# Input statistics folded into the first stage, the first layer's weights loaded in three portions, edge tables on ScalarE, TensorE warm-ups in two pauses

### Which function is being tuned?

```python
def _gn(v, G=16, eps=1e-05):                 # statistics over 2 channels x 64 x 64
    ...
    return ((g - m) / jnp.sqrt(s + eps)).reshape(v.shape)

x = x + _L0_conv_ref(_gn(x), L0_conv_weights_r, L0_conv_weights_i)   # 4 blocks of 8 x 16 modes of an FFT, mixed over channels
x = x + _L1_conv_ref(_gn(x), L1_conv_gain)   # 8 x 8 patches: DFT, mask, scaled by an edge strength (Sobel of the channel mean)
x = x + _L2_conv_ref(_gn(x), L2_conv_weight) # 5 x 5 convolution, reflected edges
x = x + _L3_conv_ref(_gn(x), L3_conv_weights)# full-size FFT convolution
```

### What was edited?

- The statistics matmul, the square root and the small chain for the input's scale and shift, and the search for the largest weight of layer 2 (`find_power`), run inside the first stage; the `stats_stage("n0")` block is gone, and ScalarE's square root runs once at the first stage's start.
- Layer 0's weights are issued in three portions on the same queue: block 0 where all four were, blocks 1 and 2 after group 0's xb loads, block 3 after group 1's.
- TensorE gets 32 extra transposes at the end of `l0_inverse_stage`, 12 in the statistics stage n1 and 40 at the end of `l2_stage`; at the start of `l1_edge_stage` 4 in place of 16. Their results are not used.
- In `l1_edge_stage` the mask's matmul comes ahead of the channel means, and ScalarE makes the masked tables (md) and one of the two squares.

The core of the diff:

```diff
-    def keep_warm(self, pe, n):
+    def keep_warm(self, pe, n, bank=7):
         for _ in range(n):
-            pe.transpose(self.psum[7][:, 0:P], self.ident[:], self.ident[:])
+            pe.transpose(self.psum[bank][:, 0:P], self.ident[:], self.ident[:])
...
@@ -232,13 +232,12 @@
                                  ALU.mult, ALU.add).then_inc(step, 1)
         dve.wait_ge(step, at + NCH + 2)
-    def stats_stage(self, name, loads=(), copies=()):
-
-
-
-
...
-                act.wait_ge(read, 4)
-                act.activation(self.sd[:], self.var[:], ACT.Sqrt, bias=self.eps[:, 0:1]).then_inc(deviation, 1)
+                norm.root(act)
             @block.vector
             def _(dve):
-                dve.wait_ge(summed, 1)
...
+        self.pr = pr
+        self.summed, self.read, self.deviation, self.done, self.rooted = (pr.sem(f"{name}_{x}") for x in (
+            "sum", "var", "dev", "norm", "rooted"))
+
+    def sum_pairs(self, pe):
+
+        pr = self.pr
+        pe.matmul(pr.psum[0][:, 0:2 * Q], pr.pair[:], pr.st[:].rearrange("p q t -> p (q t)"),
+                  start=True, stop=True).then_inc(self.summed, 1)
+
+    def root(self, act):
+
+        pr = self.pr
+        act.wait_ge(self.read, 4)
+        act.activation(pr.sd[:], pr.var[:], ACT.Sqrt, bias=pr.eps[:, 0:1]).then_inc(self.deviation, 1)
+
+    def scales(self, dve):
+
+        pr, gm, read = self.pr, self.pr.gm, self.read
+        dve.wait_ge(self.summed, 1)
+        dve.tensor_copy(gm[:].rearrange("p q t -> p (q t)"), pr.psum[0][:, 0:2 * Q]).then_inc(read, 1)
+        dve.wait_ge(read, 1)
+        dve.tensor_tensor(pr.var[:], gm[:, :, 0], gm[:, :, 0], ALU.mult).then_inc(read, 1)
+        dve.wait_ge(read, 2)
+        dve.tensor_tensor(pr.var[:], gm[:, :, 1], pr.var[:], ALU.subtract).then_inc(read, 1)
+        dve.wait_ge(read, 3)
+        dve.tensor_scalar(pr.var[:], pr.var[:], 0.0, None, ALU.max).then_inc(read, 1)
+        dve.wait_ge(self.deviation, 1)
+        dve.reciprocal(pr.rstd[:], pr.sd[:]).then_inc(self.done, 1)
+        dve.wait_ge(self.done, 1)
+        dve.scalar_tensor_tensor(pr.shift[:], gm[:, :, 0], -1.0, pr.rstd[:], ALU.mult, ALU.mult)
...
@@ -406,6 +432,12 @@
                 tile(tiles - 1, 1, tiles // 2 - 1)
                 for u in range(4):
                     transform_columns(tiles - 1, 1, u)
+                    if u == 0:
+                        filt.turn_largest(pe)
+                    if u == 1:
+                        filt.spread_largest(pe)
+                        pe.wait_ge(step, (NCH + 2) * Q)
+                        norm.sum_pairs(pe)
             @block.vector
             def _(dve):
@@ -440,26 +472,40 @@
                                                     ).then_inc(rows_read, 1)
                     pr.group_stats(dve, i, step)
                 filt.find_largest(dve)
+                filt.find_power(dve)
+                dve.wait_ge(eps, 2)
+                norm.scales(dve)
             @block.scalar
             def _(act):
                 act.sem_inc(made_read, START)
+                act.wait_ge(eps, 1)
+                act.activation(pr.sd[:, 0:1], pr.eps[:, 0:1], ACT.Sqrt, bias=pr.eps[:, 0:1]).then_inc(norm.rooted, 1)
                 for p in range(2):
                     act.sem_inc(stored[p], START)
-                with act.Fori(0, tiles // 2) as i:
+
+                def tile(i, p, last):
+
+                    n = 2 * i + p
+                    act.wait_ge(stored[p], START + 32 * i)
+                    for u in range(4):
+                        act.wait_ge(made, START + 4 * n + u + 1)
+                        for j in range(2):
+                            c = act.copy(spec[p][:, 2 * u:2 * u + 2, :, j:IB:2].rearrange("p f t m k -> p f m t k"),
+                                         ps[4 + 2 * (u % 2) + j][:].rearrange("p (f m t k) -> p f m t k", f=2, m=2, t=2))
+                        c.then_inc(made_read, 1)
+                        if last and u == 2:
+                            norm.root(act)
+                    act.wait_ge(made_read, START + 4 * n + 4)
+                    for part in range(2):
+                        act.dma_start(pr.kf[:, part, :, n, :].rearrange("s p n -> p s n"),
+                                      spec[p][:, :, part].rearrange("p s o k -> p s (o k)")).then_inc(stored[p], 16)
+
+                with act.Fori(0, tiles // 2 - 1) as i:
                     for p in range(2):
-                        n = 2 * i + p
-                        act.wait_ge(stored[p], START + 32 * i)
-                        for u in range(4):
-                            act.wait_ge(made, START + 4 * n + u + 1)
-                            for j in range(2):
-                                c = act.copy(spec[p][:, 2 * u:2 * u + 2, :, j:IB:2].rearrange("p f t m k -> p f m t k"),
-                                             ps[4 + 2 * (u % 2) + j][:].rearrange("p (f m t k) -> p f m t k", f=2, m=2, t=2))
-                            c.then_inc(made_read, 1)
-                        act.wait_ge(made_read, START + 4 * n + 4)
-                        for part in range(2):
-                            act.dma_start(pr.kf[:, part, :, n, :].rearrange("s p n -> p s n"),
...
@@ -687,11 +733,14 @@
             def _(sp):
                 for p in range(2):
                     sp.wait_ge(pr.kf_stored[p], START + 16 * (C // IB))
-                for w in range(4):
+                def load_weights(w):
+
                     for part, n in enumerate(("L0_conv_weights_r", "L0_conv_weights_i")):
                         to = (w % 2 * 2 + part) * C
                         sp.dma_start(wb[to:to + C, w // 2].rearrange("p o x y -> p (o x y)"),
                                      pr.ins[n][w].rearrange("i o x y -> i (o x y)")).then_inc(w_loaded, 16)
+
+                load_weights(0)
                 for q in range(Q - 1):
                     sp.wait_ge(negated, S * q + S)
                     for k in range(4):
@@ -705,10 +754,11 @@
                         sp.dma_start(xb[to:to + 2 * C, w // 2, q, :, 0:n].rearrange("c k x r b -> c k (x r b)"),
                                      pr.xf[q].rearrange("t c k n -> (t c) k n")[
                                          :, :, L0_OFF[w] * 2 * IB:(L0_OFF[w] + n) * 2 * IB]).then_inc(xb_loaded, 16)
+                    for w in ((1, 2), (3,), ())[q]:
+                        load_weights(w)
             @block.tensor
             def _(pe):
-                filt.spread_largest(pe)
                 fwd.products(pe)
             def last_group(eng, copy, pieces):
@@ -739,7 +789,6 @@
...
@@ -1070,6 +1119,8 @@
                                 m = pe.matmul(ps[4 * (c % 2) + q][:, h * N:(h + 1) * N], t[at, r, ROWS * c + h],
                                               mw[at, r * N:(r + 1) * N], start=r == 0, stop=r == 1)
                     m.then_inc(pixels, 1)
+                pe.wait_ge(added, Q * (NCH - 1))
+                pr.keep_warm(pe, 32, 0)
...
@@ -1156,7 +1207,16 @@
             @block.scalar
             def _(act):
-                act.wait_ge(seq, 10)
+                act.wait_ge(mask, 1)
+                act.activation(mk[:, 0:1], ps[4][:, 0:1], ACT.Relu).then_inc(mats, 1)
+                act.wait_ge(mats, 1)
+                act.activation(mk[:, 1:2], mk[:, 0:1], ACT.Copy, scale=high_mask[:, 0:1]).then_inc(mats, 1)
+                act.wait_ge(mats, 2)
+                for t in range(2):
+                    act.activation(md[:, t, :], dft[:], ACT.Copy, scale=mk[:, t:t + 1]).then_inc(mats, 1)
+                act.wait_ge(seq, 5)
+                act.activation(g1[:], g1[:], ACT.Square).then_inc(squared, 1)
+                act.wait_ge(seq, 8)
                 act.activation(g1[:], g2[:], ACT.Sqrt, bias=sq_eps[:, 0:1]).then_inc(root, 1)
                 act.wait_ge(spread, 1)
                 for q in range(Q // 2):
@@ -1164,7 +1224,9 @@
             @block.tensor
             def _(pe):
-                pr.keep_warm(pe, 16)
+                pr.keep_warm(pe, 4)
+                pe.wait_ge(gained, 16)
+                pe.matmul(ps[4][:, 0:1], band[:], gain[:], start=True, stop=True).then_inc(mask, 1)
                 order = [2 * g + k for k in range(2) for g in range(PS // 2)]
                 def mean(q, s, to, of):
...
@@ -1193,17 +1255,15 @@
                                      start=q == 0, stop=q == Q - 1)
                 last.then_inc(meant, 1)
-                pe.wait_ge(gained, 16)
-                pe.matmul(ps[4][:, 0:1], band[:], gain[:], start=True, stop=True).then_inc(mask, 1)
                 pe.wait_ge(mats, 4)
                 pe.matmul(ps[5][:, 0:2 * P], dft[:], md[:].rearrange("p t n -> p (t n)"), start=True,
                           stop=True).then_inc(mask, 1)
-                pe.wait_ge(seq, 11)
+                pe.wait_ge(seq, 9)
                 for s in range(PS):
                     last = pe.matmul(ps[2][0:B, s * PS:(s + 1) * PS], pick[:, B * s:B * s + B], es[:],
```

(79 more changed lines are left out.)

### Where does the old version spend its time?

One profiled execution on the slowest core, in us unless ns is written; L12 is line 12 of the kernel. 1 busy time (PEld: TensorE's weight loads), 2 busy tenths in 40 slices (PEclk: granted clock), 3 DMA queues, 4 the chain that ended last, 5 costly groups with the idle time before them and its releaser, 6 DMA issues. The chain is left out here.

```text
span 827.7 us, 27667 instructions
## 1 busy us (share of the span) xinstructions
PE 719.3 (87%) x11809; PEld 607.2 (73%) x11809; DVE 567.8 (69%) x1197; ACT 439.4 (53%) x775; POOL 133.9 (16%) x135
## 2 busy tenths in 40 slices
PE   8899997883678476996799999994999899989996
PEld 8899997883667445885344444443999799989996
DVE  4765662887529835987787676766877588856455
ACT  0233234786555103884699999001677888874200
POOL 0000000442000001994013223101631000000000
PEclk9899998997969775997999999996999999999998
DMA  9699996966020000000000000001000135520047
GB/s 352 252 333 307 365 288 204 203 137 136 4 61 3 2 1 1 2 2 1 1 2 2 2 1 2 2 2 64 40 3 2 59 148 204 211 94 1 2 155 257
DMA packets 47187, 80.77 MB, mean 98 GB/s; under 512 B 19426, under 2 KB 37736, under 8 KB 43512
## 3 DMA queue, kind: packets, MB, share of 16 engines
q1 hardware_dynamic: 30456, 62.65, 23.2%
q10 hardware_dynamic: 16640, 16.78, 6.1%
HBM read 50.91 MB, written 27.92 MB: 95 GB/s over the span
## 5 line engine op out<-in xcount | busy, mean ns | idle before, releaser
L1697 DVE SCALAR_TENSOR_TENSOR X<-bank,c_power,X 32x512 f32 x128 | 96.7, 756 | 36.5 <-PE bank L1647 32.9
L456 ACT COPY ks_spec<-bank 128x512 f32<-128x512 f32 x64 | 34.4, 589 | 90.8 <-PE bank L372 90.8
L1841 PE MATMUL bank<-m_xp,m_kf 128*32 128x64 f32 x2048 | 79.4, 241 | 3.5 <-DVE m_xp L1816 2.2
L1841 PEld LDWEIGHTS bank<-m_xp,m_kf 128*32 128x32 f32 x2048 | 78.3, 171 | 4.7 <-issue 4.4
L604 POOL TENSOR_SCALAR f_src<-X,rstd,shift 128x512 f32<-128x512 f32 x52 | 40.4, 780 | 228.3 <-POOLq L243 194.4
L1603 ACT ACTIVATE c_r<-X,c_nrm 32x1024 f32 (+1 forms) x56 | 75.0, 1340 | 2.4 <-DVE c_nrm L1671 1.1
L436 DVE COPY ks_rows<-bank 128x512 f32<-128x512 f32 x64 | 43.9, 686 | 40.4 <-PE bank L358 39.2
L372 PE MATMUL bank<-ks_fh,ks_rows 64*128 64x128 f32 x1152 | 69.0, 277 | 0.0
L372 PEld LDWEIGHTS bank<-ks_fh,ks_rows 64*128 64x128 f32 x1152 | 67.1, 192 | 0.0
L358 PE MATMUL bank<-ks_fw,ks_src 64*128 64x64 f32 x1024 | 61.9, 277 | 3.2 <-DVE ks_rows L439 2.6
L221 DVE BATCH_NORM_STATS2 bn<-X 128x6 f32 (+1 forms) x96 | 59.6, 681 | 6.9 <-DMA X<-in_x 5.6
(11 more groups left out here) (197 smaller groups left out, 1713.0 us busy)
## 6 DMA issues: line engine op xcount, KB each, us to landing
kf<-ks_spec ACTq DMA_DIRECT2D x16, 1024.0 KB, 9.0
m_kf<-kf SPq DMA_DIRECT2D x8, 2048.0 KB, 7.4
ks_src<-in_L_conv_weights SPq DMA_DIRECT2D x14, 1024.0 KB, 7.5
X<-in_x SPq DMA_DIRECT2D x4, 2048.0 KB, 12.9
out_y<-X SPq DMA_DIRECT2D x32, 256.0 KB, 2.6
xf<-l_y SPq DMA_DIRECT2D x12, 224.0 KB, 3.7
ks_src<-in_L_conv_weights SPq DMA_DIRECT2D x4, 512.0 KB, 5.2
l_wb<-in_L_conv_weights_r SPq DMA_DIRECT2D x4, 512.0 KB, 11.6
```

The lines of the kernel that those rows point to most:

```text
L456: c = act.copy(spec[p][:, 2 * u:2 * u + 2, :, j:IB:2].rearrange("p f t m k -> p f m t k"), ps[4 + 2 * (u % 2) + j][:].rearrange("p (f m t ...
L1697: dve.scalar_tensor_tensor(x, of.rearrange("p (y x) -> p y x", x=HN), filt.power[at, 2:3], x, ALU.mult, ALU.add).then_inc(added, 1)
L1841: last = pe.matmul(ps[4 * half + m // 8][at:at + C, m % 8 * N:(m % 8 + 1) * N], kf[p][:, j, :, H * half + m], xp[half][:, j, m].rearrange( ...
```

### How long did it take before?

| what | before |
|---|---|
| median of 3 runs (lowest to highest) | 833.39 us (831.66 to 835.65) |
| the profiled execution: its own time, its span | 829.45 us, 827.7 us |
| busy share of TensorE, VectorE, ScalarE, GpSimd | 87%, 69%, 53%, 16% |
| mean granted TensorE clock | 0.931 |
| last copy of the first stage's spectra out of PSUM ends | 136.5 us |
| the first weights' transfer of layer 0 is issued | 144.3 us |
| `l0_mix_stage`'s matmuls run | 204.7 to 227.9 us |
| last VectorE operation of `l0_inverse_stage` ends | 288.5 us |
| `l1_edge_stage`, by its first and last rows | 291.5 to 322.0 us |

### Faster or slower?

Change in run time: +0.92%.

The changed kernel took 843.04 us (median of 20 runs, 835.88 to 854.86), the kernel before 835.99 us on the same chips. The ratio is 1.0092, with a 95% interval of 1.0058 to 1.0126. Ten more runs beside other runs of the kernel before gave 1.0065 (1.0032 to 1.0098). The change makes the kernel slower by 0.65 to 0.9%, 5.5 to 7.7 us. Medians are over all runs, while the ratios leave out the executions of either kernel that fell in a second, slower state of the chip.

What follows compares the result with a forecast made beforehand. The prediction took the last xb load, delayed behind layer 0's weights in the queue, to bound the mixing's start. Sum: 833.4 + 10 (late mixing) - 4 (edge stage 3.5, layer 3 0.5) = 839.5 us, range 832 to 846.

Steps and rivals of the forecast that it cites:

- 14.6 us of weight traffic: Queue before layer 0's mixing: three of four MB stand ahead of the last store; gaps hide only 2 to 4 us.
- The way named for the other side: Small xb packets let weights pass beside them, the 3.5 us stay gained, end at 826 us; faster by over 0.5%: 0.17.
- 8 us late, up to 13 if nothing hides: Layer 0's mixing starts near 204.7 - 3.5 + 11.5 = 212.7 us or later; the sum takes 10.
- The first stage: Statistics stage and weight search gone, added matmuls cost some 0.4 us: the forward transform runs 3.5 us earlier.
- The edge stage: Channel means about 1 us sooner, 1.1 from full clock, VectorE's chain loses 0.69 and 0.6: 3.5 us together.
- Layer 3's warmer start: A warmer start of layer 3 may give 0.5 us.
- The transposes: The extra transposes fit in VectorE's statistics tails; no cost of their own in the sum.

### Why was the prediction right, and where its steps were off?

**The main cause.** The forecast was 839.5 us, slower by 0.7%, because three of the four MB of layer 0's weights were moved from a stretch where the DMA engines had room into the one that decides when the mixing starts. That is what the runs show. From group 0's first store of transformed x to the first mixing matmul it is 35.0 us in the kernel before and 48.3 and 49.1 in the two traces of the changed one, 13.3 and 14.1 more. Putting all weights back to one place, with the rest of the change kept, brought it to 37.1 us and the median from 843.04 to 835.6 us; adding only the three portions to the kernel before brought it to 50.1 us and the time to 1.0234 (1.0141 to 1.0328). In the second trace the stores of group 1 took 14.8 us in place of 6.0, behind 2 MB of weights, and those of group 2 took 10.0 in place of 5.7, behind 1 MB.

**Why it costs so nearly in full.** The forecast took 14.6 us of weight traffic at 215 GB/s, let 2 to 4 us of it hide in gaps, and so extended the chain by some 11.5 us. Measured were 13.3 and 14.1 us: only 1.3 and 0.5 us of the 14.6 were hidden. What stayed idle was the stretch of 160 to 176 us, at a share of 0.33 in the changed kernel, and there nothing was issued. The way named for the other side was that weights pass beside the small packets, for 826 us. It falls with the measured 13.3 us, and a second queue does not help either: with the portions issued from ScalarE's queue the distance was 47.3 us.

**A slip in the forecast's sum.** It puts the mixing 8 us late, up to 13 if nothing hides, and takes 10. The 8 follows from its terms (11.5 less 3.5), the 13 does not: 14.6 less 3.5 is 11.1. Counted from the first stage's last row matmul, the mixing started 7.4 and 9.8 us late in the two traces. The 10 of the sum is thus above what both show. The chain cost 1.8 and 2.6 us more than the 11.5, and the transform, which got 2.4 and 0.8 us shorter without having been forecast to, gave a part of it back.

**The first stage.** Forecast: the transform starts 3.5 us sooner, 3.9 from the stage and the search that are gone, less 0.4 for three more matmuls. Measured were 3.5 us, but by luck, from two terms that were both off. The tail grew by 1.2 us (11.7 us from the last row matmul to the last column matmul before, 12.9 after), where the added matmuls' own work had been put at 0.4. The gap from there to the first transposes shrank by 4.7 us (8.4 to 3.7) in place of 3.9: the pause was now 2.63 us, and the warm-ups ran at a granted clock of 1.00, 0.95 us in place of 1.75 at 0.50.

**A step that was missing: what the portions give back.** With all weights together, the three traces that have the new first stage show TensorE in a wait of 1.8, 2.2 and 3.0 us early in the transform, which no semaphore explains, and after the two longer ones the granted clock fell (0.89 on average from 160 to 176 us, 1.00 in the second trace of the change); with portions the longest such wait is 0.4 to 0.7 us, in the two traces of the change and in the run with two queues. From the last row matmul to group 0's first store it is 46.2 us before, 43.7 to 44.6 with the new first stage and weights together, and 40.4, 41.6 and 41.9 in the three traces with the new first stage and portions. So the portions free 2 to 4 us of the transform there. Added alone to the kernel before, which has no such long wait (0.7 us at most), they free 1.2. That instructions are fetched over the same 16 engines would fit (the profile has a queue of the kind "instruction"), but is argued, not shown.

**The edge stage.** Forecast 3.5 us, measured 3.2 in the second trace of the change and 0.9 in the first: from the last addition ahead of it to the first filter matmul behind it 40.8 us before, 37.7 and 40.0 after. In the second trace 0.9 us is the earlier start of the means, 1.0 their 8.85 in place of 9.81 us, and 1.3 VectorE's chain. In the first the means took 10.72 us, at an average clock of 0.82: VectorE's 1.3 us were there, and what the warm-ups should have brought was not. Of four traces with these warm-ups two have their gain and two have not.

**Layer 3's warmer start.** Forecast 0.5 us, measured under 0.1: 94.6 us from layer 2's last addition to layer 3's first mixing matmul in both kernels (second trace of the change).

**The transposes.** The forecast had all of them in statistics tails. The 32 stand at the end of the kernel, where they warm nothing. They ended 1.5 us ahead of the end in the trace of 836.7 us; in the trace of 852.2 us, at the lower clock, they ended 0.2 us ahead of it and cost 1.0 us.

**The sum.** Second trace: start of the transform -3.5, transform -2.4, chain of the queue +13.3, mixing itself +1.3 (23.0 to 24.3 us), edge stage -3.2: +5.5 us. First trace: -3.5, -0.8, +14.1, +1.3 and -0.9: +10.2 us. The two ratios stand for 5.5 and 7.7. In the trace of 836.7 us the first stage was also 3.3 us late before any of this; with that it gives 8.8 of the 9.0 us between the traces. The mixing's 1.3 us were not foreseen and are not explained: 24.3 to 25.1 us in five traces with the new first stage, 23.3 in the one with two queues and with portions alone. That the forecast of +6 us came so near is in part luck, since a chain that was too cheap, a transform that got shorter and an edge stage that gained only in one trace offset each other. The level of 839.5 missed the median of 843.04 mostly because the kernel before took 835.99 us beside it and not 833.39.

**What stays open.** With the weights together and all the rest, the kernel should have been 6 us faster than before and was level (1.0021, 0.9978 to 1.0063). Its trace, 2.5 us shorter than that of before, has the edge stage's gain, but only 1.6 us of the transform's lead, 2.1 us more in the queue's chain and 1.6 in the mixing, 1.8 us more ahead of the first stage's tail, and 1.9 us less from the mixing to the last addition behind it (57.4 to 55.5). Whether these are the change's or the chip's cannot be told with traces of single executions.

### What carries over to other kernels?

Before moving a transfer, read two things: the DMA share of the stretch it leaves and of the one it enters, and which wait ends last in the latter. Here it left a stretch that then stood at 0.33 and entered one that stood at 0.91 before the change and ended in the longest wait of TensorE, and 1 to 4 us gained in the first cost 13 in the second. Another queue does not help where the engines are the limit. Warm-up matmuls are judged by the granted clock of the work behind them, in more than one trace: here they brought 2.0 us or nothing. And a line of a diff says what it does only with the function it stands in.

### What did the runs show that was not expected?

- In three of the eight traces (the first of the changed kernel, the kernel before with the three portions added, and the changed kernel with the weights together and the old warm-ups) the granted clock fell to 0.50 about 18 us into the last pixel matmuls and stayed there while TensorE was busy, and they took 40.4 to 41.9 us in place of 30.3 to 31.8 (in one more, 34.2). Windows of the changed kernel's first trace:

```profile
815.00:825.00 10.00, 9.23 (x296) 9.03 (x295) 5.03 (x9) 0.00 (x0) 0.00 (x0) 0.92 0.78 285
825.00:835.00 10.00, 10.00 (x196) 10.00 (x193) 4.96 (x8) 0.00 (x0) 0.00 (x0) 0.50 0.41 152
```

  TensorE is busy throughout and does 196 matmuls in 10 us in place of 296. It is seen in kernels with and without the added transposes, its cause is not known, and its 10 us outweigh the change that is studied.
- A full issue path: with the weights issued from ScalarE's queue, the issue of four loads on SyncE's queue took 12.67 us where it took 3.61 in the changed kernel.
